# Written-out steps, keys and values from one latent transpose, and a new order around the maxima's transposes in a pipelined attention kernel

## What was changed

All steps are written out, without the loop. The two halves of a batch's latent (64 columns each) lie side by side in one 128 by 128 tile and are transposed at once; scale and bias of the latent norm are applied by ScalarE as it copies the transpose, and no longer folded into the weights beforehand. Keys and values of one half come from one product of 256 columns over 64 rows, the first from the rows 64 to 127, the second from the rows 0 to 63, with the weights stored twice; each half has a bank of its own, and ScalarE copies keys, then values, of each half. The landmark means use only the 32 columns that a half can reach, and the landmarks' own product only 64 rows. GpSimd rotates the keys before the landmark branch's products. TensorE's transposes of the maxima come after the two chunks of their slot instead of ahead of them, ScalarE's copies of them after the exponentials of that slot, and the second half of the landmark branch's exponentials moves from the end of a step into its second slot. VectorE's placing of tokens is cut in two, the first part a slot earlier, and its reciprocal of the key sums comes after the second chunk. The transposes of queries and keys also wait until the values, which lie in the same bank, are copied.

```diff
...
         wb = sb("wb", [P, D + L])
-        wkv = sb("wkv", [L + 1, 2 * D])
-        ln_g = sb("ln_g", [L, 1])
-        ln_b = sb("ln_b", [L, L + 1])
+        wkv = sb("wkv", [P, 2 * D])
+        ln_g = sb("ln_g", [P, 1])
+        ln_b = sb("ln_b", [P, 1])
         n1w = sb("n1w", [P, 1])
...
         yln = two("yln", [P, T])
-        lat = two("lat", [P, T, P])
-        latT = two("latT", [L + 1, S])
+        lat = two("lat", [P, T, L])
+        latT = two("latT", [P, P])
         kraw = two("kraw", [P, T, D])
...
                 step(s, s % 4)
-            return range(12, LAST)
-        def loop(eng, step):
-            with eng.Fori(1, 3, 1) as i:
-                for k in range(4):
-                    step(4 * i + k, k)
+            return range(4, LAST)
...
                 sp.dma_start(t[tuple(slice(None) for _ in t.shape)], dram[n]).then_inc(w_loaded, 16)
-            sp.dma_start(wkv[0:L, :], dram["wkv"]).then_inc(w_loaded, 16)
+            sp.dma_start(wkv[:, :], dram["wkv"]).then_inc(w_loaded, 16)
             load_x(1, 1)
...
             last = steps(step)
-            loop(sp, step)
             for s in last:
...
             def rope_k(b, p):
-                pool.wait_ge(k_ready, b + 1)
+                pool.wait_ge(k_ready, 2 * b + 2)
                 pool.wait_ge(qrope_ready, 2 * b + 2)
...
                 if there(s + 1):
+                    rope_k(s + 1, g_)
                     soft_k(s + 1, g_)
-                    rope_k(s + 1, g_)
                 if there(s - 3):
...
             last = steps(lambda s, r: step(s, r) if s > FIRST else None)
-            loop(pool, step)
             for s in last:
...
-            def k_copy(b, p):
-                act.wait_ge(k_filled, b + 1)
+            def kv_copy(b, p, i):
+                act.wait_ge(kv_filled, 2 * b + 2)
                 act.wait_ge(krope_ready, past(2 * (b - 1)))
-                copy(kraw[p][:, :, :], m0[:, 0:S].rearrange("p (t n) -> p t n", t=T)).then_inc(k_ready, 1)
-            def v_copy(b, i):
-                act.wait_ge(v_filled, b + 1)
                 act.wait_ge(pv_filled, past(2 * (b - 3)))
-                for t in range(T):
-                    ins = copy(head_slots(vals[i][:, t, :, :], 0, HD),
-                               m1[:, t * D:(t + 1) * D].rearrange("p (j i d) -> p j i d", i=2, d=HD))
-                ins.then_inc(v_ready, 1)
+                for t, bank in ((1, m1), (0, m0)):
+                    copy(kraw[p][:, t, :], bank[:, 0:D]).then_inc(k_ready, 1)
+                    copy(head_slots(vals[i][:, t, :, :], 0, HD),
+                         bank[:, D:2 * D].rearrange("p (j i d) -> p j i d", i=2, d=HD)).then_inc(v_ready, 1)
+            def latT_copy(b, p):
+                act.wait_ge(latT_filled, b + 1)
+                act.activation(latT[p][:, :], m0[:, 0:P], ACT.Identity, scale=ln_g[:, 0:1], bias=ln_b[:, 0:1]).then_inc(latT_ready, 1)
...
                 if there(G):
-                    k_copy(G, g_)
-                    v_copy(G, (r + 1) % 4)
+                    kv_copy(G, g_, (r + 1) % 4)
                 early_exp(3)
+                if there(G):
+                    soft_exp(G, g_, 1)
+                early_exp(4)
                 if there(A):
                     evac(A, mT_filled, mT_ready, mT[1][:, :], m1h[0:PARTS * HG * T, 0:P], 2, 1)
-                early_exp(4)
...
                     evac(F_, projA_filled, projA_ready, qkv[f][:, 0, :], m0[:, 0:3 * D], 2, 0)
+                late_exp(4)
                 if there(M):
                     evac(M, mT_filled, mT_ready, mT[0][:, :], m1h[0:PARTS * HG * T, 0:P], 2, 0)
-                late_exp(4)
...
                 if there(F_):
-                    evac(F_, latT_filled, latT_ready, latT[f][:, :], m0[0:L + 1, 0:S])
+                    latT_copy(F_, f)
                 if there(M):
...
                     exp_chunk(M, 0, 2)
-                if there(F_):
-                    soft_exp(F_, f, 1)
...
                 act.dma_start(t_[P // 2:P, :].bitcast(u32), dram[n]).then_inc(rest_loaded, 16)
-            act.wait_ge(lnb_filled, 1)
-            copy(wkv[L:L + 1, :], m1[L:L + 1, 0:2 * D]).then_inc(bias_ready, 1)
+            act.wait_ge(w_loaded, 16 * NW)
             act.wait_ge(setup, 16)
...
             last = steps(step)
-            loop(act, step)
             for s in last:
...
                 for t in range(T):
-                    dve.tensor_scalar(lat[p][:, t, 0:L], qy[p][:, t, D:D + L], ymv[p][:, t, 0:1], yln[p][:, t:t + 1],
+                    dve.tensor_scalar(lat[p][:, t, :], qy[p][:, t, D:D + L], ymv[p][:, t, 0:1], yln[p][:, t:t + 1],
                                       ALU.subtract, ALU.mult).then_inc(lat_ready, 1)
...
                 dve.tensor_tensor(taken[:, :], m2[:, T * E:(T + 1) * E], taken[:, :], ALU.add).then_inc(slot_ready, 1)
+            def place_rest(b, p):
+                n = 5 * b
                 dve.tensor_tensor(chosen[:, :, :], cand[:, :, :], top16[p][:, :, :], ALU.mult).then_inc(slot_ready, 1)
...
                     pv_norm(O, o_, 1)
-                if there(G):
-                    soft_sum(G, g_)
                 reduce(0, 0)
+                if there(W):
+                    place(W, w)
                 if there(F_):
...
                 reduce(0, 1)
+                if there(G):
+                    soft_sum(G, g_)
                 if there(F_):
...
                 if there(W):
-                    place(W, w)
+                    place_rest(W, w)
                 if there(F_):
...
-            for t_ in lat:
-                dve.memset(t_[:, :, L:P], 1.0)
             for t_ in mid:
...
-            dve.wait_ge(bias_ready, 1)
-            dve.tensor_scalar(wkv[0:L, :], wkv[0:L, :], ln_g[:, 0:1], None, ALU.mult).then_inc(w_ready, 1)
             dve.wait_ge(late_loaded, 16 * NLATE)
...
             last = steps(first_step)
-            loop(dve, step)
             for s in last:
...
                 pe.wait_ge(projA_ready, 2 * b + 2)
-                for t in range(T):
-                    ins = pe.transpose(m0[:, t * P:(t + 1) * P], lat[p][:, t, :], ident[:, :])
-                ins.then_inc(latT_filled, 1)
-            def k_(b, p):
+                pe.transpose(m0[:, 0:P], lat[p][:, :, :].rearrange("p t l -> p (t l)"), ident[:, :]).then_inc(latT_filled, 1)
+            def kv_(b, p):
                 pe.wait_ge(latT_ready, b + 1)
-                for t in range(T):
-                    ins = mm(m0[:, t * D:(t + 1) * D], latT[p][:, t * P:(t + 1) * P], wkv[:, 0:D])
-                ins.then_inc(k_filled, 1)
-            def v_(b, p):
                 pe.wait_ge(l0_ready, 2 * b)
-                for t in range(T):
-                    ins = mm(m1[:, t * D:(t + 1) * D], latT[p][:, t * P:(t + 1) * P], wkv[:, D:2 * D])
-                ins.then_inc(v_filled, 1)
+                for t, bank in ((1, m1), (0, m0)):
+                    rows_ = slice(t * L, (t + 1) * L)
+                    mm(bank[:, 0:2 * D], latT[p][rows_, :], wkv[rows_, :]).then_inc(kv_filled, 1)
...
                 pe.wait_ge(krope_ready, 2 * b + 2)
+                pe.wait_ge(v_ready, 2 * b + 2)
                 for t in range(T):
...
                     pe.wait_ge(exp_ready, 12 * b + 6 * g + 4)
-                    pe.wait_ge(v_ready, b + 1)
+                    pe.wait_ge(v_ready, 2 * b + 2)
                 if piece == 2:
...
                 else:
-                    pe.wait_ge(v_ready, b + 3)
+                    pe.wait_ge(v_ready, 2 * (b + 2) + 1)
                 pe.wait_ge(msplit_ready, 4 * (2 * b + g + 1))
...
                 if isinstance(b, int) and b < 2:
-                    pe.wait_ge(v_ready, b + 1)
+                    pe.wait_ge(v_ready, 2 * b + 1)
                 else:
...
                 for t in range(T):
-                    mm(m1[:, 0:D], pool4[:, t, :], kh[p][:, t, :], start=(t == 0), stop=(t == T - 1))
+                    landmarks = slice(t * L // T, (t + 1) * L // T)
+                    mm(m1[landmarks, 0:D], pool4[:, t, landmarks], kh[p][:, t, :])
                 for t in range(T):
...
                 pe.wait_ge(klC_ready, b + 1)
-                mm(m1[:, 0:D], klC[p][:, 0:D], klC[p][:, 0:D]).then_inc(gram_filled, 1)
+                mm(m1[:, 0:D], klC[p][0:L, 0:D], klC[p][0:L, 0:D]).then_inc(gram_filled, 1)
...
                 if there(G):
-                    k_(G, g_)
-                    v_(G, g_)
+                    kv_(G, g_)
                 if there(O):
...
-                if there(A):
-                    mT_(A, 1)
                 if there(W):
...
                 exps(0, 4)
+                if there(A):
+                    mT_(A, 1)
                 vals_(0, 0)
...
                     projA(F_, f, 0)
-                if there(M):
-                    mT_(M, 0)
                 if there(A):
...
                 exps(1, 4)
+                if there(M):
+                    mT_(M, 0)
                 vals_(1, 0)
...
             pe.wait_ge(w_loaded, 16 * NW)
```

(15 more changed lines are left out.)

## The program it belongs to

```python
xn = layernorm(x)
x = x + landmark_attention(xn) + ffn(xn)

def landmark_attention(h):                 # 64 landmarks
    q, k = softmax(h @ Wq + bq), softmax(h @ Wk + bk)
    v = h @ Wv + bv
    kl = k.reshape(B, 64, 4, D).mean(axis=2)
    k1, k2, k3 = einsum(q, kl), einsum(kl, k), k * v
    return k1 @ (k2 @ k3)

def ffn(x):                                # 16 heads of 8, latent of 64, 4 experts
    n = rmsnorm(x, norm1_w)
    q = n @ Wq.T
    latent = layernorm(n @ Wdkv.T, ln_g, ln_b)
    k, v = latent @ Wuk.T, latent @ Wuv.T
    q, k = rope(q), rope(k)
    x = x + softmax(causal(q @ k.T / sqrt(8))) @ v @ Wo.T
    return x + moe(rmsnorm(x, norm2_w))    # top-1 expert: relu(x W1 + b1) W2 + b2
```

## Baseline

| | us |
|---|---|
| three runs | 523.76, 526.71, 526.76 |
| median | 526.71 |
| the profiled execution, its own time | 526.52 |
| its span in the profile | 524.5 |

### Its profile

How to read it: one execution, slowest core, us unless ns; L and a number is a source line. 1 busy time by engine, 2 the same in 40 slices (tenths; PEclk the granted TensorE clock), 3 DMA queues, 4 the chain that set the end, 5 groups by cost and what they waited for, 6 DMA issues and landing times. The chain is left out here.

```text
span 524.5 us, 14936 instructions
## 1 busy us (share of the span) xinstructions
PE 443.0 (84%) x4597; PEld 336.2 (64%) x4597; DVE 367.7 (70%) x1217; ACT 294.2 (56%) x802; POOL 281.3 (54%) x412
## 2 busy tenths in 40 slices
PE   0567899999999999969999999999988940999993
PEld 0246666676767676747667766667765520899993
DVE  4345767888888878857888888887887533466662
ACT  0233566566665656536656666666654611677771
POOL 4264435546547575627474664757343241477774
PEclk9997899999999999979999999999999965899997
DMA  7614514335162423422443515243351132333430
GB/s 199 121 41 104 133 53 106 85 72 125 42 145 65 116 85 82 115 45 83 95 111 66 138 36 139 74 94 95 74 133 34 53 150 71 93 104 99 108 87 18
DMA packets 42608, 48.37 MB, mean 92 GB/s; under 512 B 8833, under 2 KB 35526, under 8 KB 42028
## 3 DMA queue, kind: packets, MB, share of 16 engines
q1 hardware_dynamic: 36828, 37.71, 29.3%
q0 software_dynamic: 2656, 6.31, 3.5%
q10 hardware_dynamic: 3056, 3.48, 2.9%
HBM read 31.73 MB, written 15.55 MB: 90 GB/s over the span
## 5 line engine op out<-in xcount | busy, mean ns | idle before, releaser
L863 DVE TENSOR_REDUCE nmax<-ps_max 128x2 f32<-128x512 f32 (+1 forms) x192 | 130.6, 688 | 55.1 <-PE ps_max L1142 51.2
L650 ACT ACTIVATE prob<-ps_exp 128x512 f32<-128x512 f32 x192 | 114.9, 599 | 66.2 <-PE ps_exp L1142 65.9
L1142 PE MATMUL ps_max<-kst,qst 128*128 128x128 bf16 (+1 forms) x768 | 77.6, 224 | 3.7 <-DMA kst<-k_parts 2.7
L1142 PE MATMUL ps_exp<-qst,kst 128*128 128x128 bf16 (+1 forms) x768 | 76.3, 222 | 0.2 <-DMA qst<-mT 0.2
L1142 PE MATMUL ps_pv<-prob,vals 128*32 128x128 f32 (+1 forms) x1024 | 68.7, 341 | 0.0
L1142 PEld LDWEIGHTS ps_max<-kst,qst 128*128 128x128 bf16 (+1 forms) x768 | 58.7, 102 | 10.6 <-issue 3.8
L449 POOL TENSOR_TENSOR kh<-eqk,sk 128x256 f32<-128x256 f32 x16 | 9.8, 612 | 94.0 <-DVE sk L853 94.0
L1142 PEld LDWEIGHTS ps_exp<-qst,kst 128*128 128x128 bf16 (+1 forms) x768 | 56.0, 99 | 3.4 <-issue 0.4
L523 POOL DMA_INDIRECT by_expert<-rows,slot_u x32 | 33.6, 1050 | 30.3 <-DVE slot_u L947 25.2
L1142 PE MATMUL ps_max<-mask,ident 128*128 128x150 bf16 (+1 forms) x192 | 49.3, 257 | 0.0
L1142 PE MATMUL ps_exp<-mask,ident 128*128 128x150 bf16 (+1 forms) x192 | 48.9, 254 | 0.0
(11 more groups left out here) (177 smaller groups left out, 1048.9 us busy)
## 6 DMA issues: line engine op xcount, KB each, us to landing
qst<-q_parts SPq DMA_DIRECT2D x96, 96.0 KB
kst<-k_parts SPq DMA_DIRECT2D x96, 96.0 KB
tile_in<-by_expert SPq DMA_DIRECT2D x35, 128.5 KB, 2.1
q_parts<-part SPq DMA_DIRECT2D x16, 192.0 KB
k_parts<-part SPq DMA_DIRECT2D x16, 192.0 KB
x_in<-in_x SPq DMA_DIRECT2D x16, 128.0 KB, 2.2
q_parts<-part SPq DMA_DIRECT2D x16, 128.0 KB
prob<-in_w SPq DMA_DIRECT2D x2, 1024.0 KB, 4.8
```

The lines of the kernel that those rows point to most:

```text
L650: act.activation(dst, src, ACT.Exp).then_inc(exp_ready, 1)
L863: dve.tensor_reduce(dst, src, axis=AX.X, op=ALU.max, negate=True).then_inc(max_read, 1)
L1142: return pe.matmul(o_, lhsT, rhs, start=start, stop=stop)
```

## On the chip

Change in run time: +0.97%.

The changed kernel takes 531.74 us (529.45 to 531.92, five runs) against 526.71 us (523.76 to 528.17, five runs): a ratio of 1.0097, 95% interval 1.0056 to 1.0139. It is about 1% slower, outside the range of 486 to 515 us. The profiled execution took 529.45 us, its span is 527.7 us.

What follows compares the result with a forecast made beforehand. TensorE was taken to bound the steps: 0.7, 0.2 and 0.3 us sum to 1.2 us a step, some 20 us, plus about 6 us once for the loop; 526.7 - 20 - 6 gives 500 us, range 486 to 515.

Steps and rivals of the forecast that it cites:

- What TensorE no longer does or waits for in a step should shorten every step.: TensorE, busy 76.3 of 80 us, bounds the steady stretch; whatever it is spared shortens each of about 17 steps of 23.3 us.
- The wait at the maxima's transposes: TensorE's wait at line 1305, nearly 1.0 us a step; behind a pair of chunks it should go, 0.7 us counted.
- Keys and values from the two halves of the rows: TensorE's product, 1.10 us a step; if matmuls on different row halves overlap, 0.5 us goes, 0.3 counted.
- The latent transpose: One of two latent transposes on TensorE goes, about half of 0.44 us a step; 0.2 us counted.
- The loop's way back: Writing the steps out removes, once, a 5.14 us gap and the slower product at a lower clock behind it: about 6 us.
- VectorE, at 84%, keeps the rest from being won: VectorE, busy 67.1 of 80 us in the steady stretch, limits the gain beyond 1.2 us a step, some 20 us in all.
- The way named for a slower kernel: Maxima's transposes come later, their spread delays exponentials, row halves don't overlap: step loses 1.6, gains 1.2 us; 530 us; slower: 0.05.

## Afterwards

### Why the prediction was wrong

The main cause: GpSimd's rotation of the keys, moved ahead of the landmark products, runs just while VectorE splits the maxima (rounds them to bf16 parts in four short operations). Two of the four operations take 0.69 and 0.65 us instead of 0.17. The norm of the values behind them comes 1.0 us late in each step, and TensorE waits 1.84 us for it ahead of the token ranks. With the rotation held back until the split was done, and nothing else changed, the kernel took 515.74 us, 0.9845 of the time before, instead of the changed kernel's 1.0097: a difference of 13 us. Putting two like products on GpSimd at that moment into the kernel before made it 539.19 us, 1.0259 of its time: 13 us again. A part of the price came by TensorE's clock: in the changed kernel's profiled execution two steps took 24.8 us instead of 23.71, with a granted clock of 0.93 behind the wait, 2.2 us in all.

The collision itself, in the timelines: each of VectorE's two long operations starts while a GpSimd product is running and ends within 0.05 us of that product's end. The Trainium skill, "SBUF — State Buffer", section "Who interferes with whom", states that a VectorE instruction with two SBUF inputs contends with a GpSimd instruction that reads SBUF, that a cast can contend with GpSimd where it enters a two-port mode, and: "Whoever issues first gets the shared pair for the whole instruction". The trace agrees: a cast and a two-input operation wait, and the norm, whose one input comes from PSUM, takes 0.29 us beside GpSimd's next operation, as it does alone. In which mode the cast ran, the trace does not show.

Point by point:

- "What TensorE no longer does or waits for in a step should shorten every step." This is the step that failed first. TensorE was busy 95% of a step, but at one spot of each step it waited for a chain on VectorE: the last two reductions, the split, the norm, and behind it TensorE's token ranks. The change made this chain 1.0 us longer. The forecast took VectorE's 84% as room. It did not place GpSimd's new order in time, though before the change GpSimd was idle at just that spot, until the key sums came, and so was kept out of VectorE's way. The price could be seen before: at 258.88 us of the kernel before, one short VectorE operation takes 0.75 us beside a product of the rotation.
- The wait at the maxima's transposes (in the step from 254.01 us two waits, 0.6 and 0.2 us), of which 0.7 us a step were counted as won. The wait itself went, but next to nothing was won by it. In the kernel before, the transpose started at 256.58 and the norm, for which the ranks behind it wait, ended at 256.66: two waits lay side by side, and the list of waits shows only the first. Taking one away uncovered the other. With the transposes put back ahead of the chunks the changed kernel took 1.0087 of the time before against 1.0097, no difference; and with the collision gone 0.84 us of waiting for the norm remained. Only with the norm moved ahead of the split too did a step lose it, from 22.71 to 22.06 us, and the time fell to 512.63 us, from 0.9845 to 0.9730 of the time before.
- Keys and values from the two halves of the rows, counted as 0.3 us: the product fell from 1.10 to 0.70 us. The latent transpose, counted as 0.2: from 0.44 to 0.33 us. These terms were real: with the rotation held a step is 0.57 us shorter than in the kernel that is only written out (22.71 against 23.28 us), and 0.48 us of that is TensorE's busy time (21.56 against 22.04 us). Only 0.09 us is left for all the waits together, where 0.7 was counted.
- The loop's way back, counted as 6 us: written out alone, the kernel before took 518.2 us against 525.77, 7 to 8 us less. This term was right. The gap of 5.14 us stood at the loop's way back alone, and no written-out step has it. The Trainium skill, "Runtime: NRT & Kernel Launch", section "Instruction fetch mechanics", says that a taken branch to instructions that are not at hand stalls for their fetch. The trace fits that, but no run shows that the gap is a fetch.
- "VectorE, at 84%, keeps the rest from being won": the right engine, but as a limit on the gain and not as the one that ends a wait.
- The way named for a slower kernel, 530 us by waits in front of the exponentials for the spread of the maxima, is near the time by chance: TensorE waited 0.3 us in all for the DMA that brings them between 60 and 400 us. Its sum also kept the full gain of 1.2 us a step although it supposed that the row halves, 0.3 us of it, bring nothing.

The sum by ratios: writing out -1.3%, the collision +2.5%, all the rest together -0.2% (less than the runs can tell from nothing), which gives the 1.0% measured. That the rest is so little although a step is 0.57 us shorter is open in part. In the profiled executions, from the sixth to the last product of keys and values the kernel with the rotation held gains 5.6 us on the one that is only written out (227.3 against 232.9 us), but it comes to that sixth product 3.0 us later (131.75 against 128.78 us). It is 1.0 us late at the first of these products and 4.2 us at the second. Between the two its TensorE is busy 13.7 us where the other's is busy 11.2 us: two products of 384 columns, for instance, take 1.65 us together where they take 0.91 us in the other, though the granted clock is 1.00 in both. Why they are slower there, no run shows. The second half of the landmark branch's exponentials, which the change moved to a later place, costs TensorE a wait of 1.7 us at the start; but the other waits 2.1 us for the rotated keys just behind that spot, and after both the lag is still 0.9 us (35.39 against 34.45 us).

### What to carry to other kernels

When work moves on an engine off the critical path, look at what the other engines do at its new place, and above all whether a chain of short VectorE operations runs there: two products of 0.7 us on GpSimd made two such operations four times as long, 0.69 and 0.65 us instead of 0.17. Before counting a wait as won, look one instruction further: the next one may be waiting for something that ends at the same time, which the list of waits doesn't show. An engine that waits for an input may be keeping order by that; giving it the input earlier, or letting it do something else first, ends this.

### What the runs showed of the hardware

- An operation on 128x16 numbers takes 0.17 us on VectorE alone and up to 0.69 us beside a GpSimd product of 128x256 (0.72 us). In two back-to-back GpSimd products VectorE lost time twice, once in each.
- Two fp32 products over 64 rows each, on different halves of the rows and into different banks, overlap, but not fully: they took 0.70 us against 1.10 us for as many columns over 65 rows, less, but not half of it. The overlap is read from these times; the trace lists the passes only as one group.
- Two steps of the changed kernel took 24.8 instead of 23.71 us, with a granted clock of 0.93 on average, behind the wait of 1.84 us; other steps with the same wait kept 1.00. With the rotation held, where that wait is 0.84 us, all twelve steps from 86 to 359 us had 1.00.
